# Twelve-head attention block: fused slope and maximum, exchanged copies, and a residual summed on TensorE

**Trace summary.** The page is one execution under the profiler, slowest core; times in us unless marked ns, Lnnn a source line. Parts: engine busy times, 40 slices in busy tenths (PEclk is TensorE's granted clock), DMA queues, the critical chain, the costliest instruction groups (busy, mean ns, idle before and its releaser), DMA issues.

```text
span 245.1 us, 3552 instructions
## 1 busy us (share of the span) xinstructions
PE 234.1 (95%) x1306; PEld 187.4 (76%) x1306; DVE 202.3 (83%) x415; ACT 137.8 (56%) x209; POOL 35.6 (15%) x34
## 2 busy tenths in 40 slices
PE   7999999999999999999998999989999999999990
PEld 3567997799879987985795959956665579999880
DVE  0898997869986998799999789979976578879674
ACT  4287686779973989315573844773356333861200
POOL 4000000650065006500000000000000000092000
PEclk9999999999999999999999999999999999999997
DMA  7999999896979399999819754063063005700001
GB/s 250 406 337 394 366 420 417 349 362 227 396 302 338 133 360 420 410 416 406 342 51 408 315 196 192 0 231 134 0 261 128 0 0 193 323 0 4 0 0 64
DMA packets 12609, 58.53 MB, mean 239 GB/s; under 512 B 2663, under 2 KB 3114, under 8 KB 12458
## 3 DMA queue, kind: packets, MB, share of 16 engines
q1 hardware_dynamic: 12562, 58.30, 61.5%
q10 hardware_dynamic: 30, 0.00, 0.0%
HBM read 57.83 MB, written 0.47 MB: 238 GB/s over the span
## 4 chain that ended last, share of the span: by engine, by line
PE 48%; DVE 22%; issue 17%; ACT 6%; POOL 5%; DVEq 0%; POOLq 0%
PE bank L479 10%; DVE nodes L1501 5%; PE bank L452 4%; PE bank L517 3%; PE bank L519 3%; POOL lows L428 3%; DVE highs L1533 3%; PE bank L917 3%; PE bank L667 3%; PE bank L521 3%; PE bank L657 3%; PE bank L655 3%; DVE stats L1366 2%; ACT act_parts L1101 2%; DVE norm L1382 2%
## 5 line engine op out<-in xcount | busy, mean ns | idle before, releaser
L1354 DVE TENSOR_TENSOR lows<-ring,highs 128x1536 fp32r<-128x1536 f32 x24 | 47.5, 2010 | 0.7 <-ACT highs L1025 0.6
L1025 ACT CAST highs<-ring 128x1536 fp32r<-128x1536 f32 x30 | 42.9, 1482 | 5.6 <-DMA ring<-in_stream 5.6
L422 POOL TENSOR_TENSOR rstd<-mv,mhalf 128x1 f32<-128x1 f32 x9 | 5.0, 551 | 196.1 <-DVE mv L1373 196.1
L655 PE MATMUL bank<-highs,act_parts 128*128 128x384 f32 x96 | 32.9, 343 | 0.1
L657 PE MATMUL bank<-lows,act_parts 128*128 128x384 f32 x96 | 32.3, 336 | 0.0
L452 PE MATMUL bank<-warm 128*128 128x512 bf16 x92 | 24.7, 404 | 1.3 <-POOL warm L403 1.3
L479 PE MATMUL bank<-ring,actT 128*128 128x384 f32 x72 | 25.0, 496 | 0.0
L428 POOL TENSOR_TENSOR lows<-ring,highs 128x1536 fp32r<-128x1536 f32 x6 | 20.8, 3474 | 9.3 <-DVE act_parts L1472 5.6
L479 PEld LDWEIGHTS bank<-ring,actT 128*128 128x128 f32 x72 | 13.4, 193 | 9.4 <-issue 1.6
L667 PE MATMUL bank<-highs,act_parts 128*128 128x384 f32 x108 | 20.4, 338 | 0.0
L667 PEld LDWEIGHTS bank<-highs,act_parts 128*128 128x128 f32 x108 | 18.7, 188 | 0.3 <-issue 0.3
(11 more groups left out here) (261 smaller groups left out, 484.2 us busy)
## 6 DMA issues: line engine op xcount, KB each, us to landing
ring<-in_stream SPq DMA_DIRECT2D x65, 768.0 KB, 7.1
ring<-in_edge SPq DMA_DIRECT2D x2, 768.0 KB, 8.6
region<-in_att SPq DMA_DIRECT2D x1, 1024.0 KB, 4.5
att_c<-in_att SPq DMA_DIRECT2D x1, 768.0 KB, 8.8
pair<-in_att SPq DMA_DIRECT2D x1, 768.0 KB, 8.4
region<-in_att SPq DMA_DIRECT2D x1, 768.0 KB, 6.4
ring<-in_edge SPq DMA_DIRECT2D x1, 640.0 KB, 10.9
x<-in_x SPq DMA_DIRECT2D x1, 384.0 KB, 3.1
```

The lines of the kernel that those rows point to most:

```text
L655: pe.matmul(bank_[:, 0:HALF], high, highs_r[:, b:b + HALF], start=opens and k == 0, stop=True, skip_group_check=True)
L1025: act.copy(highs_r[:, u], ring[:, u]).then_inc(sem("weight_high"), 1)
L1354: v.tensor_tensor(lows_r[:, u], ring[:, u], highs_r[:, u].bitcast(F32), ALU.subtract).then_inc(sem("weight_low"), 1)
```

**Starting point.**

| | before |
|---|---|
| median of three runs | 247.41 us |
| profiled execution, its own time | 246.92 us |
| its span in the trace | 245.1 us |
| TensorE matmuls busy (PE) | 234.1 us, 95% |
| VectorE busy (DVE) | 202.3 us, 83% |
| ScalarE busy (ACT) | 137.8 us, 56% |
| mean granted TensorE clock, share of full speed | 0.995 |
| chain that ended last | PE 48%, DVE 22%, issue 17%, ACT 6% |

**Task.**

```python
ft = jnp.einsum('nhd,od->nho', hv, W)
a1 = jnp.sum(ft * attn_l, axis=-1)
a2 = jnp.sum(ft * attn_r, axis=-1)
e = jax.nn.leaky_relu(a1[src] + a2[dst], negative_slope=0.2)
m = jax.ops.segment_max(e, dst, num_segments=n)
w = jnp.exp(e - m[dst])
denom = jax.ops.segment_sum(w, dst, num_segments=n)
alpha = w / jnp.maximum(denom[dst], 1e-16)
agg = jax.ops.segment_sum(alpha[:, :, None] * ft[src], dst, num_segments=n)
res = jnp.einsum('nhd,od->nho', hv, W_res)
out = jax.nn.relu((agg + res).reshape(n, H * DOUT))
# around it: x = layernorm(x + out)
```

**Modification.** The copy of the raw logits becomes a rectifier that gives max(4x, 0). One operation per head then forms -0.2 (x + max(4x, 0)), which is the negated leaky logit, and its row minimum; the exponential takes it with scale -1. ScalarE's copy of the second half of the features goes to VectorE, and VectorE's copy of the first bank of transposed weights goes to ScalarE. The residual projection accumulates in banks that two warming matmuls fill first, and for the last bank TensorE adds the scaled sums to it by a product with the identity, which it waits for ahead of the warming matmuls of the next block.

```diff
@@ x_transposes @@
-                keep_warm(filled, W_COPY)
+                if n == 0:
+                    keep_warm(A[2], 1)
+                    keep_warm(A[3], 1)
+                else:
+                    keep_warm(filled, W_COPY)
@@ residual projection on TensorE @@
-                          start=True, stop=True)
+                          start=False, stop=True, skip_group_check=True)
@@ head_transposes_back @@
-                pe.wait_ge(sem("ft"), min(b, 1) + 1)
+                pe.wait_ge(*((sem("second_ft"), 1) if b else (sem("ft"), 1)))
@@ aggregate_heads @@
-                pe.wait_ge(*((sem("b1_alphaT"), b) if b else (sem("b1_first_alphaT"), 1)))
+                pe.wait_ge(sem("b1_alphaT"), b + 1)
...
+            def add_scaled(b):
+
+                pe.wait_ge(sem("b1_scaled"), b)
+                pe.matmul(A[2 + b // 2][:, b % 2 * QUAD:(b % 2 + 1) * QUAD], ident[:, :],
+                          norm[:, b * QUAD:(b + 1) * QUAD], start=False, stop=True, skip_group_check=True
+                          ).then_inc(sem("b1_summed"), 1)
...
             aggregate_heads(2)
+            add_scaled(2)
@@ head_exponentials on ScalarE @@
-                act.wait_ge(sem("b1_max"), b + 1)
+                act.wait_ge(sem("b1_max"), 4 * b + 4)
                 for h in range(4 * b, 4 * b + 4):
-                    ins = act.activation(e12[:, h, :], e12[:, h, :], ACT.Exp, bias=small[:, 16 + h:17 + h])
+                    ins = act.activation(e12[:, h, :], e12[:, h, :], ACT.Exp, bias=small[:, 16 + h:17 + h],
+                                         scale=-1.0)
@@ copy_raw @@
-                               ACT.Copy).then_inc(sem("b1_raw"), 1)
+                               ACT.Relu, scale=1.0 / SLOPE - 1.0).then_inc(sem("b1_raw"), 1)
@@ order on ScalarE @@
             copy_ft(0)
-            copy_ft(1)
             head_exponentials(2)
+            copy_alphas(0)
             copy_alphas(1)
@@ head_maximum on VectorE @@
-                step(leaky(e12[:, 4 * b:4 * b + 4, :]))
-                v.tensor_reduce(small[:, 16 + 4 * b:20 + 4 * b], e12[:, 4 * b:4 * b + 4, :], AX.X, ALU.max,
-                                negate=True).then_inc(sem("b1_max"), 1)
+                for h in range(4 * b, 4 * b + 4):
+                    v.tensor_tensor_reduce(e12[:, h, :], EB[b][:, (h % 4) * P:(h % 4 + 1) * P], e12[:, h, :],
+                                           -SLOPE, -MASKED, ALU.add, ALU.min, small[:, 16 + h:17 + h]
+                                           ).then_inc(sem("b1_max"), 1)
@@ order on VectorE @@
             head_sums(1)
-            v.wait_ge(sem("b1_alphaT_psum"), 1)
-            v.tensor_copy(alphaT12[:, 0:4, :].rearrange("p h n -> p (h n)"), A[0][:, :]
-                          ).then_inc(sem("b1_first_alphaT"), 1)
+            v.wait_ge(sem("ft_psum"), 2)
+            v.tensor_copy(h_nat[:, HALF:D], A[1][:, 0:HALF]).then_inc(sem("second_ft"), 1)
             head_sums(2)
@@ end of the block on VectorE @@
-                else:
-                    v.wait_ge(sem("b1_scaled"), b)
-                step(v.tensor_tensor(norm[:, s], A[2 + b // 2][:, b % 2 * QUAD:(b % 2 + 1) * QUAD], norm[:, s], ALU.add))
-                step(v.scalar_tensor_tensor(x[:, s], norm[:, s], 0.0, x[:, s], ALU.max, ALU.add))
+                elif b == 1:
+                    v.wait_ge(sem("b1_scaled"), b)
+                else:
+                    v.wait_ge(sem("b1_summed"), 1)
+                summed = A[2 + b // 2][:, b % 2 * QUAD:(b % 2 + 1) * QUAD]
+                if b < 2:
+                    step(v.tensor_tensor(norm[:, s], summed, norm[:, s], ALU.add))
+                    summed = norm[:, s]
+                step(v.scalar_tensor_tensor(x[:, s], summed, 0.0, x[:, s], ALU.max, ALU.add))
                 half_stats(b, x[:, s], D)
```

More of the change, by code:

```diff
@@ L1598, in _ @@
             weigh("c2", U_C2, range(3, 7))
+            EB = [G[0], G[1], T[0]]
             def head_maximum(b):
                 v.wait_ge(sem("b1_raw"), b + 1)
-                step(leaky(e12[:, 4 * b:4 * b + 4, :]))
-                v.tensor_reduce(small[:, 16 + 4 * b:20 + 4 * b], e12[:, 4 * b:4 * b + 4, :], AX.X, ALU.max,
-                                negate=True).then_inc(sem("b1_max"), 1)
+                for h in range(4 * b, 4 * b + 4):
+                    v.tensor_tensor_reduce(e12[:, h, :], EB[b][:, (h % 4) * P:(h % 4 + 1) * P], e12[:, h, :],
+                                           -SLOPE, -MASKED, ALU.add, ALU.min, small[:, 16 + h:17 + h]
+                                           ).then_inc(sem("b1_max"), 1)
             def head_sums(b):
```

**After the run.** The edit cost 0.59% of the run time.

The kernel after takes 248.13 us (median of 20 executions, 247.17 to 250.70), the kernel before 247.06 us (20 executions, 246.53 to 249.15). The ratio is 1.0059 with a 95% interval of 1.0035 to 1.0084: slower by 0.86 to 2.08 us, within 1%. It is not the quotient of the medians (1.0043), which differ by 1.07 us; it lies near that of the means, 248.72 and 247.32 us (1.0057).

A forecast was written before the change was run, and what follows sets the result against it. The prediction took a relay between TensorE, ScalarE and VectorE to bound the kernel, with little of VectorE's savings reaching the end. A lasting loss of about 0.5 us at the next block's transposes gave 247.9 us, range 246.8 to 249.1.

The forecast's parts named there:

- The main cause: End of block, TensorE: waits for the last scaled sums near 161.5 us, so the 17 warming matmuls start near 161.95 us.
- No part of the fused maximum reaches the end: Logit relay, VectorE: fused maximum saves some 0.55 us per bank, but ScalarE sets the pace and little reaches the end.
- Aggregation 0.1 to 0.2 us earlier: TensorE's aggregation: ends 0.1 to 0.2 us earlier, third exponentials about 0.3 us earlier, second transposes starting where they did.
- x ready 0.6 us earlier: End of block: the residual sum on TensorE replaces VectorE's last 0.42 us addition, so x is ready about 0.6 us earlier.
- A loss of 0.5 us at the transposes: Next block's transposes: warming matmuls end near 165.6 us, about 0.5 us after the transposes' old start; that loss stays.
- The lower clock as a rare way out: TensorE's wait before the added matmul lowers its clock, warming matmuls take twice 3.7 us: about 251.6 us; slower chance 0.06.

**Why the prediction was nearly right, and where its steps failed.**

**The main cause.** The matmul that sums the last bank's residual stands in TensorE's queue ahead of the 17 warming matmuls and waits for ScalarE's last scaled sums. TensorE idles for 1.02 us, and the warming matmuls, which before ran in time that TensorE had free and ended 0.73 us ahead of the next block's transposes, begin 1.73 us later, counted from the first logit matmul of the block, and hold the transposes up. With the sum put back on VectorE, and all else as in the kernel after, the way from the first logit matmul to the next block's first product fell from 20.29 to 19.51 us, that of the kernel before (19.52 us). With the sum on TensorE as the only change it was 20.27 us. The prediction named this cause and its direction. That its 247.9 us lies so near the measured 248.13 is in part luck: it added about 0.5 us to the 247.41 us that the kernel before had in three runs, but in 20 executions the kernel before has a median of 247.06 us, and the difference of the medians is 1.07 us.

**No part of the fused maximum reaches the end: right.** The prediction took 0.55 us off VectorE per bank and put nearly all of it behind ScalarE. The first bank's slope and maximum took 0.93 us in place of 1.41 us, 0.48 us less: the prediction had put 0.85 us, counted between starts of operations, against the two durations. VectorE then waited 0.29 and 0.38 us for ScalarE, and with the fused maximum as the only change the first product of the next block came 19.51 us after the first logit matmul, in place of 19.52.

**Aggregation 0.1 to 0.2 us earlier: wrong, it was 0.00.** The third exponentials did begin earlier, 8.24 us after the first logit matmul in place of 8.60. But TensorE takes the heads in order, and the second transposes wait for VectorE's feature copy, which lands as late as the second weights did: they began at 9.47 us in both kernels. All that follows on TensorE hangs on them, and aggregation of the last banks stayed at 11.67 us.

**x ready 0.6 us earlier: wrong, it was 0.21 us later.** The added matmul was put at 0.45 us and took 0.70 us. Before, VectorE was still busy with the second bank when the last sums were scaled, so its addition was not waiting for them; now VectorE waits 0.70 us. It starts 0.46 us after the matmul's end in the trace, a gap that the prediction put at nothing. With the sum on TensorE as the only change this gap was 0.10 us, and `x` came 0.16 us earlier, so the gap decides between earlier and later.

**A loss of 0.5 us at the transposes: right in mechanism, too small.** The transposes began 0.83 us later, counted from the first logit matmul (18.84 against 18.01 us), and the first product 0.77 us later. Of the 0.33 us missing, 0.25 us are the last scaled sums: the gain in aggregation did not come, and the added matmul began 14.64 us after the first logit matmul, where the prediction's 161.5 us are 14.39. The warming matmuls then began 0.54 us behind its start in place of 0.45. The prediction took 3.7 us for the warming matmuls, where the timeline of the kernel before has 3.83; in the chain of waits they measured 3.67. With 12 warming matmuls in place of 17 and the matmul kept, the first product came back to 19.73 us: without five of them the queue is no longer the limit, and 0.21 us remain for the later `x`.

**The lower clock as a rare way out: underrated in chance, overrated in price.** The prediction had it only as the way to a clearly slower kernel, at the full price of 3.7 us for warming matmuls that take twice their time. In one of three traces of the changed kernel the granted clock fell from 1.00 (2.4 GHz) to 0.50 (1.2 GHz) behind the idle microsecond, came back during the warming matmuls, and cost 1.67 us. The Trainium skill, "TensorE: Matmul & The Clock Gate", in its Part 1 on the clock gate, states that this gate passes the clock at half or at full rate and at no value between; the trace agrees, with 0.50 and 1.00 in whole stretches and 0.89 and 0.86 only in the two stretches in which it changes. The same part of the Trainium skill says that one kernel runs a different number of matmuls at the low clock from run to run, as counted at the kernel's start; here the difference lies within the kernel, where one trace has the fall and two have none.

If four to eight of the 20 executions (four by their mean clock, eight by their time) had the same 1.67 us, that is an estimate of 0.33 to 0.67 us in the mean; with the 0.77 us that the waiting matmul costs at the full clock it makes 1.1 to 1.4 us, beside 1.46 us by the ratio (0.0059 of 247.06 us). The 0.77 us are shown; the share of executions with a lower clock is inferred from times and mean clocks. Mean clocks below 0.991 came only in kernels with the waiting matmul, in 11 of 44 executions, and in none of 59 without it.

**What to carry to other kernels.**

An instruction that waits for a late result does not only cost its own time on an in-order engine: it moves everything queued behind it, fillers such as the warming matmuls too, from free time onto the path. Before work is moved to an engine that looks free, read what stands behind the place in its queue and how much slack that has; here 0.73 us of slack met a 1.73 us delay. And a saving on one engine of a relay is worth what the next wait leaves of it, here nothing.

**What the runs showed of the hardware that was not expected.**

- In one of three traces of the kernel after, TensorE's idle microsecond (1.02 us), behind aggregation in 64-column matmuls, was followed by a granted clock of 0.50 in the stretches from 163.0 to 166.0 us, although the matmuls behind it were dense. The other two traces, with a wait of 1.02 and 1.01 us, kept 1.00.
- Between the end of the added matmul in the trace and the VectorE operation that waits for it lie 0.46 us in all three traces of the kernel after (162.72 to 163.18 us in the first), and 0.10 us where the sum on TensorE was the only change (163.01 to 163.11 us). The chain of waits of the kernel with 12 warming matmuls books most of it as "issue". What it is stays open; it did not set the end where 17 warming matmuls stood behind the sum.

```profile
162.58 0.71 PE bank L848 x2
...
163.35 0.40 issue
163.74 0.44 DVE x L1661
```

- The reduction of two operands with a minimum, one of them read from PSUM, ran at 0.21 us for 128 columns in fp32, the step of the same kind of operation with both operands in SBUF.
